# One tile's work on TensorE: a shared half written once, the rest of a wide tile behind a choice made for every tile

### What does this kernel compute?

```python
onehot = sel[:, :, None] == jnp.arange(E)[None, None, :]
combine = jnp.sum(topw[:, :, None] * onehot, axis=1)
W1e, W2e = _stack_experts(w1, w2)
h = jnp.einsum('td,edw->tew', xf, W1e)
h = jnp.square(jax.nn.relu(h))
y = jnp.einsum('tew,ewd->ted', h, W2e)
out = jnp.einsum('ted,te->td', y, combine)
```

### Which lines change?

On TensorE alone each tile now has a step that is run whatever its width: up for the first 256 columns, the row transposes, the first two activation transposes and the first five down products. Then a choice is made, for every tile, by the same test as before (that of the turn). A wide tile goes on with up for the second 256 columns, two more transposes and its seven other down products; a narrow one with its sixth down product. A wide up is so made of twelve products of 256 columns where it was six of 512. ScalarE and VectorE keep their turns of two tiles; in wide ones they wait for the second halves, by two new semaphores, where they waited for the whole.

```diff
+DOWN_SHARED = 5
...
+    def wide_now(words, first):
+
+        oldest = max(first - AHEAD, 0)
+        return ((words[oldest // SLOTS] >> (3 * (oldest % SLOTS))) & (EXPERTS - 1)) < WIDE
...
-            need(act, up_done, j - 1)
+            need(act, up_more if width == MAXW else up_done, j - 1)
...
-            need(act, up_done, j + 1)
+            need(act, up_more if width == MAXW else up_done, j + 1)
...
-            need(act, act_turned, j + 1)
+            need(act, act_more if width == MAXW else act_turned, j + 1)
...
-            need(dve, act_turned, j - 1)
+            need(dve, act_more if width == MAXW else act_turned, j - 1)
...
-        def split_product(o, pairs, parts):
+        def split_product(o, terms, opens=True, closes=True):
 
             n = 0
-            for lh, ll, rh, rl in pairs:
+            for lh, ll, rh, rl in terms:
                 for a, c in ((lh, rh), (lh, rl), (ll, rh)):
                     n += 1
-                    last = nc.tensor.matmul(o, a, c, start=(n == 1), stop=(n == parts))
+                    last = nc.tensor.matmul(o, a, c, start=opens and n == 1, stop=closes and n == 3 * len(terms))
             return last
 
-        def up(j, u, e, width):
-            need(pe, x_lo_ready, j + 1)
-            need(pe, act_ready, j - 1)
-            w = bass.ds(e * MAXW, width)
-            split_product(bank[2 + u % 2][:, 0:width], [
+        def up(j, u, e, part):
+            if part == 0:
+                need(pe, x_lo_ready, j + 1)
+                need(pe, act_ready, j - 1)
+            w = bass.ds(e * MAXW + NARROW_W * part, NARROW_W)
+            split_product(bank[2 + u % 2][:, NARROW_W * part:NARROW_W * part + NARROW_W], [
                 (x_hi[:, u % 2, P * k:P * k + P], x_lo[:, u % 2, P * k:P * k + P], w1_parts[k][:, 0, w],
-                 w1_parts[k][:, 1, w])
-                for k in range(KC)], 3 * KC).then_inc(up_done, 1)
-
-        def act_turn(j, u, width):
-            need(pe, act_ready, j + 1)
-            need(pe, a_lo_ready, j - 1)
-            for f in range(width // P):
+                 w1_parts[k][:, 1, w]) for k in range(KC)]).then_inc((up_done, up_more)[part], 1)
+
+        def act_turn(j, u, part):
+            if part == 0:
+                need(pe, act_ready, j + 1)
+                need(pe, a_lo_ready, j - 1)
+            for f in range(2 * part, 2 * part + 2):
                 last = nc.tensor.transpose(bank[4 + u % 2][:, P * f:P * f + P], act_w[:, u % 2, P * f:P * f + P],
                                            ident[:])
-            last.then_inc(act_turned, 1)
-
-        def down(j, u, e, width):
-            chunks = width // P
-            need(pe, a_lo_ready, j + 1)
-            need(pe, y_ready, j - 1)
+            last.then_inc((act_turned, act_more)[part], 1)
+
+        def down(j, u, e, part, wide=False):
+            if part == 0:
+                need(pe, a_lo_ready, j + 1)
+                need(pe, y_ready, j - 1)
             hi, lo = (w[:].rearrange("p c n -> p (c n)") for w in (w2_hi, w2_lo))
-            at = [bass.ds(e * (FC * DIM) + f * DIM, DIM) for f in range(chunks)]
-            split_product(bank[6 + u % 2][:, 0:DIM], [
-                (a_hi[:, u % 2, P * f:P * f + P], a_lo[:, u % 2, P * f:P * f + P], hi[:, at[f]], lo[:, at[f]])
-                for f in range(chunks)], 3 * chunks).then_inc(down_done, 1)
+            products = []
+            for f in range(FC if wide else 2):
+                at = bass.ds(e * (FC * DIM) + f * DIM, DIM)
+                a, b = (x[:, u % 2, P * f:P * f + P] for x in (a_hi, a_lo))
+                products += [(a, hi[:, at]), (a, lo[:, at]), (b, hi[:, at])]
+            products = products[:DOWN_SHARED] if part == 0 else products[DOWN_SHARED:]
+            for n, (a, w) in enumerate(products):
+                last = nc.tensor.matmul(bank[6 + u % 2][:, 0:DIM], a, w, start=(part == 0 and n == 0),
+                                        stop=(part == 1 and n == len(products) - 1))
+            if part == 1:
+                last.then_inc(down_done, 1)
 
         def expert_at(words, j):
 
             return (words[j // SLOTS] >> (3 * (j % SLOTS))) & (EXPERTS - 1)
 
-        def step(words, turn, u, width):
-            j = turn * SLOTS + u
+        def step(words, j):
+            turn, u = j // SLOTS, j % SLOTS
             if j < TILES:
-                up(j, u, expert_at(words, j), width)
+                up(j, u, expert_at(words, j), 0)
             if j + AHEAD < TILES:
                 x_turn(j + AHEAD, u, (u + AHEAD) % SLOTS, turn + (u + AHEAD) // SLOTS)
             if 1 <= j <= TILES:
-                act_turn(j - 1, u + 1, width)
+                act_turn(j - 1, u + 1, 0)
             if j == 2:
 
                 pe.wait_ge(w2_split.lo_ready, 2)
                 pe.wait_ge(pads_zero, 2)
             if 2 <= j <= TILES + 1:
-                down(j - 2, u, expert_at(words, j - 2), width)
+                down(j - 2, u, expert_at(words, j - 2), 0)
+
+        def wide_step(words, j):
+            u = j % SLOTS
+            if j < TILES:
+                up(j, u, expert_at(words, j), 1)
+            if 1 <= j <= TILES:
+                act_turn(j - 1, u + 1, 1)
+            if 2 <= j <= TILES + 1:
+                down(j - 2, u, expert_at(words, j - 2), 1, wide=True)
+
+        def narrow_step(words, j):
+            if 2 <= j <= TILES + 1:
+                down(j - 2, j % SLOTS, expert_at(words, j - 2), 1)
 
         x_turn(0, 0, 0, 0)
         x_turn(1, 1, 1, 0)
         pe.wait_ge(table.ready, 1)
         pe.wait_ge(w1_lo_ready, KC)
         pe.wait_ge(w1_zero, 2 * KC)
-        all_turns(pe, step)
+        words = []
+        for j in range(TILES + AHEAD):
+            if j % SLOTS == 0 and j < TILES:
+                words.append(word_at(pe, j))
+            step(words, j)
+            with pe.If(wide_now(words, j - j % TURN)):
+                wide_step(words, j)
+            with pe.Else():
+                narrow_step(words, j)
 
     return Programs(sync, gpsimd, scalar, vector, tensor)
 
```

More of the change, by code:

```diff
@@ L1738, in experts @@
         "act_turned", "a_hi_ready", "a_lo_ready", "down_done", "y_ready", "may_add"))
-    row_used, sp_passed = (sem(n) for n in ("row_used", "sp_passed"))
+    row_used, sp_passed, up_more, act_more = (sem(n) for n in (
+        "row_used", "sp_passed", "up_more", "act_more"))
     added = [sem(f"added{i}") for i in range(RING)]
@@ L1755, in need, with word_at @@
             engine.wait_ge(s, value)
+    def word_at(engine, j):
+        n = j // SLOTS
+        return engine.value_load(table.word_of[0:1, n:n + 1], min_val=0, max_val=EXPERTS ** SLOTS - 1)
+    def wide_now(words, first):
+        oldest = max(first - AHEAD, 0)
+        return ((words[oldest // SLOTS] >> (3 * (oldest % SLOTS))) & (EXPERTS - 1)) < WIDE
     def all_turns(engine, step):
@@ L1763, in all_turns @@
             if first % SLOTS == 0 and first < TILES:
[L1764 to L1767, removed]
+                words.append(word_at(engine, first))
+            with engine.If(wide_now(words, first)):
                 for j in range(first, first + TURN):
-                    step(words, j // SLOTS, j % SLOTS, MAXW)
+                    step(j // SLOTS, j % SLOTS, MAXW)
             with engine.Else():
                 for j in range(first, first + TURN):
-                    step(words, j // SLOTS, j % SLOTS, NARROW_W)
+                    step(j // SLOTS, j % SLOTS, NARROW_W)
     def sync(sp):
@@ L1836, in scalar, with x_high @@
     def scalar(act):
-        def x_high(j, u):
+        def x_high(j, u, width):
             need(act, x_turned, j + 1)
-            need(act, up_done, j - 1)
+            need(act, up_more if width == MAXW else up_done, j - 1)
             nc.scalar.activation(x_hi[:, u % 2], bank[u % 2][:, 0:DIM], ACT.Copy).then_inc(x_hi_ready, 1)
         def take_relu(j, u, width):
-            need(act, up_done, j + 1)
+            need(act, up_more if width == MAXW else up_done, j + 1)
             need(act, act_ready, j - 1)
@@ L1858, in take_y, with step @@
             nc.scalar.activation(y[:, u % RING], bank[6 + u % 2][:, 0:DIM], ACT.Copy).then_inc(y_ready, 1)
-        def step(words, turn, u, width):
+        def step(turn, u, width):
             j = turn * SLOTS + u
@@ L1864, in step @@
             if j + AHEAD < TILES:
-                x_high(j + AHEAD, u)
+                x_high(j + AHEAD, u, width)
             if 1 <= j <= TILES:
@@ L1877, in scalar @@
             act.dma_start(queue_d[bass.ds(at, P), :], table.filler[:]).then_inc(table.filled, 16)
-        x_high(0, 0)
-        x_high(1, 1)
+        x_high(0, 0, MAXW)
+        x_high(1, 1, MAXW)
         act.wait_ge(table.ready, 1)
```

### Where does the old version spend its time?

The page is one execution under the profiler, slowest core; times in us unless marked ns, Lnnn a source line. Parts: engine busy times, 40 slices in busy tenths (PEclk is TensorE's granted clock), DMA queues, the critical chain, the costliest instruction groups (busy, mean ns, idle before and its releaser), DMA issues.

```text
span 713.9 us, 15707 instructions
## 1 busy us (share of the span) xinstructions
PE 636.7 (89%) x5098; PEld 552.5 (77%) x5098; DVE 468.4 (66%) x1218; ACT 308.1 (43%) x669; POOL 320.6 (45%) x292
## 2 busy tenths in 40 slices
PE   5599797999999999999999999823999999988883
PEld 5599785788787887878878887612899999988883
DVE  5077478677978779777797775773555444555551
ACT  1463045326343363443533446520555545555552
POOL 6350134331561824608237081654254444456674
PEclk9699999999999999999999999955999999999998
DMA  6640577010110111101111010414344544467774
GB/s 217 202 119 1 113 211 274 2 41 19 61 60 10 64 49 54 67 2 60 61 47 46 1 60 31 150 65 142 54 84 78 83 78 76 82 97 119 125 104 49
DMA packets 37214, 58.10 MB, mean 81 GB/s; under 512 B 5726, under 2 KB 31066, under 8 KB 36506
## 3 DMA queue, kind: packets, MB, share of 16 engines
q1 hardware_dynamic: 21282, 35.08, 16.6%
q0 software_dynamic: 14160, 20.13, 16.0%
q10 hardware_dynamic: 1672, 1.57, 0.7%
HBM read 28.30 MB, written 27.42 MB: 78 GB/s over the span
## 4 chain that ended last, share of the span: by engine, by line
PE 76%; DVE 8%; issue 4%; ACT 3%; POOL 3%; another core or an unknown queue 3%; DMA 2%; SPq 0%; ACTq 0%; DVEq 0%; POOLq 0%
PE bank L1482 26%; PE bank L1940 20%; PE bank L1555 7%; PE bank L1525 4%; PE bank L1511 3%; PE bank L1956 3%; PE bank L555 2%; PE bank L1543 2%; PE bank L556 2%; POOL queue_d L902 2%; PE bank L1930 2%; PE bank L538 1%; ACT banded L419 1%; PE bank L1611 1%
## 5 line engine op out<-in xcount | busy, mean ns | idle before, releaser
L1829 POOL DMA_INDIRECT out<-y,token_at x71 | 111.4, 1569 | 104.7 <-SPq L1806 96.5
L902 POOL DMA_INDIRECT queue_d<-row,slot x56 | 59.6, 1065 | 129.1 <-DVE slot L1286 114.2
L1898 DVE SCALAR_TENSOR_TENSOR act_w<-relu,queue_rows 128x512 f32<-128x512 f32 (+1 forms) x71 | 44.6, 628 | 98.1 <-ACT relu L1846 47.0
L1482 PE MATMUL bank<-xt_hi,w_first 128*128 128x512 f32 x256 | 93.2, 409 | 0.0
L1482 PE MATMUL bank<-w_first,xt_hi 128*128 128x512 f32 x256 | 84.0, 410 | 3.8 <-DVE xt_lo L1114 3.6
L893 POOL TENSOR_TENSOR second_half<-second_half,q_inv 128x512 f32<-128x512 f32 x64 | 64.9, 1041 | 36.3 <-DVE q_inv L1133 36.2
L964 ACT ACTIVATE k_exps<-bank,k_negmax 128x512 f32<-128x512 f32 x64 | 44.2, 690 | 68.9 <-DVE k_negmax L1140 59.4
L956 ACT ACTIVATE second_half<-second_half 128x512 f32<-128x512 f32 x64 | 40.3, 632 | 71.2 <-DVE second_half L1124 53.4
L1940 PE MATMUL bank<-w_hi,a_hi 128*128 x214 | 65.9, 308 | 0.4 <-issue 0.2
L1846 ACT ACTIVATE relu<-bank 128x512 f32<-128x512 f32 (+1 forms) x71 | 35.3, 498 | 66.6 <-PE bank L1940 43.9
L1482 PEld LDWEIGHTS bank<-w_first,xt_hi 128*128 128x128 f32 x256 | 45.7, 190 | 19.5 <-issue 7.4
(11 more groups left out here) (202 smaller groups left out, 1584.8 us busy)
## 6 DMA issues: line engine op xcount, KB each, us to landing
queue_rows<-queue_d SPq DMA_DIRECT2D x71, 129.0 KB
store<-in_L_ffn_w SPq DMA_DIRECT2D x4, 1536.0 KB, 10.4
out<-res SPq DMA_DIRECT2D x8, 512.0 KB, 2.9
h_d<-store SPq DMA_DIRECT2D x6, 512.0 KB, 9.0
h_in<-h_d SPq DMA_DIRECT2D x6, 512.0 KB, 4.0
windows<-taps_d SPq DMA_DIRECT2D x4, 512.0 KB, 4.9
wqk<-in_L_attn_w_qkv SPq DMA_DIRECT2D x1, 2048.0 KB, 11.9
out<-y,token_at POOLq DMA_INDIRECT x71
```

What stands on the lines that cost most here:

```text
L902: pool.indirect_dma_start(out=queue_d, in_=row_of(b)[:, t, c, :], in_offset=None, out_offset=bass.IndirectOffsetOnAxis(ap=slot[:, TT * c + ...
L1482: last = nc.tensor.matmul(o, a, c, start=(n == 1), stop=(n == 3 * len(pairs)))
L1829: pool.indirect_dma_start(out=out, in_=y[:, j % RING, :], in_offset=None, compute_op=ALU.add, out_offset=bass.IndirectOffsetOnAxis(ap=toke ...
L1898: nc.vector.scalar_tensor_tensor(out=act_w[:, u % 2, 0:width], in0=relu[:, u % 2, 0:width], scalar=rows[:, u, DIM:DIM + 1], in1=relu[:, u ...
```

### How fast was the old version?

| what | value |
|---|---|
| time, median of 3 | 715.81 us (715.66 to 716.48) |
| time of the profiled execution | 715.65 us |
| its span | 713.9 us |
| mean granted TensorE clock | 0.958 |
| TensorE busy, matmuls | 636.7 us, 89% of the span |
| VectorE, ScalarE, GpSimd busy | 66%, 43%, 45% |
| products w_hi by a_hi in down (L1940) | 214 in 71 tiles |
| instruction-fetch queue q8 over the span | 61 packets, 1.00 MB |

### What was expected?

The prediction took TensorE to set the time in the expert stage, where the change acts. Its terms, +4 + 8 + 4 - 4 - 2, sum to +10 us; it forecast 725 us, range 711 to 740.

### Faster or slower?

Change in run time: +3.1%.

The changed kernel takes 738.19 us (737.71 to 740.57, 8 runs) against 716.41 us (715.56 to 717.04) for the kernel before: 1.0313 times as long, 95% interval 1.0299 to 1.0326. The span of the profiled execution grew by 23.2 us, from 713.9 to 737.1 us.

A forecast was written before the change was run, and what follows sets the result against it.

The forecast's parts named there:

- the 16 us counted as loss: Expert stage: +4 us for restarted product runs, +8 us for narrow-phase choices and +4 us for wide-phase choices.
- the wide phase was counted as TensorE's own work, with no term for a wait: Wide phase, to about 625 us: TensorE's products follow without a gap, so added work lengthens the span one for one.
- +4 us for more runs of products: Wide tiles: restarted runs, with the second start of the transposes, cost about 0.12 us for each of 36 tiles.
- Halving the columns is free: Wide up products: cutting 512 columns into two of 256 should halve each product's time, so it costs nothing.
- +4 us for choices that show in the wide phase: Wide phase: twice as many choices, behind short products, may partly show, 36 times 0.1 us; the least certain term.
- +8 us for 17 more choices in the narrow phase: Narrow phase: 17 more choices at about 0.45 us, if one costs the same after one tile as after two.
- The strongest opposite case in the prediction: Narrow phase: short jumps cost almost nothing, most of 10.3 us of pauses goes, restarts cost 4, time 710 us; faster 0.2.
- -4 us since the code is shorter: Narrow phase: code shorter by a third with short jumps, so the few long pauses, up to 1.2 us, mostly go.
- -2 us that GpSimd's slack hides: Narrow phase: GpSimd's adds have a little slack and hide perhaps 2 us.

### Why the prediction missed by more than half of the loss

The forecast was 725 us (the terms add up to 10 us, the forecast is 9 over the time before), against a measured loss of 22 us. The direction was right, and in good part by luck: 12 of the 16 us counted as loss were for choices, which cost nothing in the wide phase and less than before in the narrow one.

- **The step that failed: the wide phase was counted as TensorE's own work, with no term for a wait.** The prediction said that TensorE has no gap there, so that only what is added to its work lengthens the span. But the change put up's second half behind five down products. It so closed a loop over three engines: five down products and six up products on TensorE, relu 0.61 us on ScalarE, then the square 0.75 us and, behind it in VectorE's order, the low part of the activations 0.68 us, for which the next down waits. The trace of the changed kernel repeats this loop every 4.16 us; a wide tile took 3.45 us before, and 34 of them make 24.2 us, more than the whole 23.2 us by which the span grew. This loop is the main cause of the loss. With all down products moved behind the choice, and nothing else, the kernel took 713.35 us in place of 738.19, at 3.47 us a wide tile. With relu and the square cut to half their columns in wide tiles, which leaves out half of the activations and changes no matmul instruction, it took 722.97 us, at 3.70 us a wide tile. The margin could have been read beforehand: before the change the low part was ready at 574.09 us and wanted at 575.57, 1.48 us to spare, of which 1.35 can be used up. The change took the row transposes, four activation transposes, five down products and half of up, about 1.95 us of TensorE's work, from between up's end and the product that takes the low part. The difference, an estimate of 0.60 us a wide tile, is near the 0.71 measured. The prediction looked at what TensorE had to do and not at when its results were given to the others.
- **"+4 us for more runs of products": too small.** It counted 0.12 us a wide tile. Where down too was in two runs but nothing waited, the period was 3.70 us against 3.45 before: 0.25 us a tile, 9 us for 36 tiles. Most of it comes from cutting down: with down whole, and the second half of up and of the transposes apart, it was 3.47 us. In the changed kernel the loop sets the period, and most of these starts fall into time in which TensorE would else wait.
- **"Halving the columns is free": right.** Up in two halves in the old order gave 3.41 us a tile, no more than before.
- **"+4 us for choices that show in the wide phase": none.** With a choice for every tile and down whole, TensorE was busy for 40.00 of 40 us between 560 and 600.
- **"+8 us for 17 more choices in the narrow phase": wrong sign.** A step is timed here from the row transposes of the step before to its own. Before, the first tile of a turn took 2.37 to 2.67 us, 2.52 in the mean, and the second 1.82, so a choice cost about 0.7 us for two tiles. After, most tiles take 1.94 to 2.15 us, so it costs about 0.2 us a tile. Eight tiles from 657.73 to 674.41 us took 2.09 us each; the same eight steps took 2.26 before (632.36 to 650.42 us). The strongest opposite case in the prediction, that a jump over half a tile costs almost nothing, was near the truth for this phase. The Trainium skill, "Advanced Engine Details and Errata", section "Control Flow Timing", has a compare-and-branch at about 108 ns; the 0.2 us a tile, which holds other work too, is about twice that, and the 0.7 us of a turn before is far above it. Whether the shorter jump or its place in the code makes it cheaper, the runs don't separate.
- **"-4 us since the code is shorter": the reason isn't borne out, the size is not far off.** The few long pauses, up to 1.2 us, were put down to the length of the code. Before there were five from 0.84 to 1.18 us, 5.2 us in all. Four of them come at every eighth step, where the program loads the next word of the table, and in each kernel that was run, whatever the length of its code, the narrow phase pauses at these steps: before, steps 48, 56 and 64 took 3.24 to 3.29 us and other first tiles of a turn 2.52; after, the same steps took 2.54 to 2.69 us against 2.0. So 0.5 to 0.7 us a word stays, though no run takes the load alone away. After, four pauses of 0.41 to 0.57 us are left, 1.9 us in all; a part of what went is the cost of the turn's choice, counted above. The fifth pause, 1.12 us, stood between the fifth and the sixth product of the first narrow up and not ahead of the tile, and is gone after; what made it isn't shown. The Trainium skill, "Runtime: NRT & Kernel Launch", section "Instruction fetch mechanics", says that instructions are fetched in blocks of 16 KiB; the trace agrees with 0.87 MB in 53 packets, down from 1.00 MB in 61. No run shows what the eight saved blocks are worth.
- **"-2 us that GpSimd's slack hides": it hid nothing of a loss, and its adds held back a gain.** From step 40 to step 64 TensorE gained 4.3 us on the kernel before (50.13 us against 54.38), and 2.2 us of that reached the end. From 644.74 us on the chain that ended last holds only GpSimd's adds and the landing of their transfers, where TensorE stood in it before. Adds run in series there, one every 1.86 us, broken by pauses of 2.6 to 3.5 us: from 705.21 to 729.41 us fourteen adds follow each other at that pace. ScalarE, which never waited for an add to land before, now waits 6.0 us for six of them. With TensorE at about 2.0 us a tile, the adds set the end.

What stays open: the choice made once a turn, with the changed kernel's order of products, took 749.88 us, 12 us more than the changed kernel. In the two traces 2.6 us of that lie ahead of the wide steps 3 to 37, 2.1 in these steps (0.06 us a tile) and 7.2 between steps 40 and 68. The last part is the pauses at the turns, which the kernel before has too and which account for 2.4 us of it there, and 4.8 us of slow tiles, near 2.5 us or more each from about 700 us on. The granted clock is 1.00 from 700 to 730 us, and no run explains them.

### What carries over to other kernels?

When work is moved within the queue of the busiest engine, look at the results that it hands to other engines and at how long those need until it takes the answer back. Measure that margin in the trace before (here 1.48 us) and take from it the work that the new order no longer has in between (here 1.95 us); that TensorE was busy for 40 of 40 us said nothing about it. If a step is to be cut for a choice, let what others wait for come first: the same kernel with up's second half ahead of all down products was 24.8 us faster, and slightly faster than the original.

### What did the runs show that was not expected?

- Cutting the columns of a product in two cost nothing, as forecast: twelve products of 256 columns took 1.37 us. But cutting the twelve down products in runs of five and seven cost 0.23 us a tile (3.70 us, with half of relu and the square left out so that nothing waited, against 3.47 with down whole). The two runs take 0.73 and 0.83 us where the one took 1.42, 0.14 us more; the first product of a run is 0.20 to 0.22 us ahead of the next and not 0.12. Where the rest of the 0.23 us lies isn't worked out.
- A choice before which all of a narrow tile's work but one product was shared cost about 0.2 us a tile, one over bodies of two tiles about 0.7 us.
- Each eighth step, where TensorE loads a word of the table, is 0.5 to 0.7 us longer in the narrow phase. In the wide phase of the kernel before no pause shows there.
- The adds of GpSimd, which in the kernel before stand in the chain that ended last only from 702.30 us, fill it in the changed kernel from 644.74 us on.
